# Token loads, condition and weight loads and the modulation products in one stage

## The diff under test

The separate load stage is gone. The modulation stage issues all loads: the four conditions first, counted on a semaphore of their own; then the four layers' weights, each with its own semaphore; then the constants and, last, the tokens, which only SyncE waits for, before it leaves the block. The exponential waits for the conditions alone, and TensorE waits for each layer's weights in front of that layer's products.

```diff
-def load_stage(nc, x_dram, xT, consts, dram):
-
-    with ExitStack() as ctx:
-        st = Stage(nc, ctx, "load")
-        loaded = st.sem("loaded")
-        names = list(consts)
-        block = ctx.enter_context(nc.Block())
-
-        @block.sync
-        def _(sp):
-            sp.dma_start(xT[:, :], x_dram).then_inc(loaded, 16)
-            for n in names:
-                sp.dma_start(consts[n][:, :], dram[n]).then_inc(loaded, 16)
-            sp.wait_ge(loaded, 16 * (1 + len(names)))
-
-
-def modulation_stage(nc, mod, dram):
+def modulation_stage(nc, mod, xT, consts, dram):
+
 
     with ExitStack() as ctx:
         st = Stage(nc, ctx, "mod")
@@
-        loaded, exped, stepped, multiplied = (st.sem(n) for n in ("loaded", "exped", "stepped", "multiplied"))
+        c_in, x_in, exped, stepped, multiplied = (st.sem(n) for n in ("c_in", "x_in", "exped", "stepped", "multiplied"))
+        w_in = [st.sem(f"w_in{n}") for n in range(4)]
+        names = list(consts)
         block = ctx.enter_context(nc.Block())
 
         @block.sync
         def _(sp):
             for n in range(4):
-                sp.dma_start(cT[:, n, :], dram[f"c{n}"]).then_inc(loaded, 16)
-                sp.dma_start(w[:, n, :], dram[f"wmod{n}"]).then_inc(loaded, 16)
+                sp.dma_start(cT[:, n, :], dram[f"c{n}"]).then_inc(c_in, 16)
+            for n in range(4):
+                sp.dma_start(w[:, n, :], dram[f"wmod{n}"]).then_inc(w_in[n], 16)
+            for n in names:
+                sp.dma_start(consts[n][:, :], dram[n]).then_inc(x_in, 16)
+            sp.dma_start(xT[:, :], dram["xT"]).then_inc(x_in, 16)
+            sp.wait_ge(x_in, 16 * (1 + len(names)))
 
         @block.scalar
         def _(act):
-            act.wait_ge(loaded, 128)
+            act.wait_ge(c_in, 64)
             act.activation(e[:, :, :], cT[:, :, :], ACT.Exp, scale=-1.0).then_inc(exped, 1)
 
         @block.tensor
         def _(pe):
             pe.wait_ge(stepped, 3)
             for n in range(4):
+                pe.wait_ge(w_in[n], 16)
                 for j in range(6):
                     mm = pe.matmul(ps[:, 6 * n + j, :], w[:, n, j * P:(j + 1) * P], silu[:, n, :],
                                    start=True, stop=True)
@@
-        load_stage(nc, dram["xT"], xT, consts, dram)
-        modulation_stage(nc, mod, dram)
+        modulation_stage(nc, mod, xT, consts, dram)
```

## The program it belongs to

```python
x = L0_attn_x
mod = (_silu(L0_c) @ L0_wmod).reshape(L0_c.shape[0], 6, 1, -1)
sa, ca, ga, sb, cb, gb = (mod[:, 0], mod[:, 1], mod[:, 2], mod[:, 3], mod[:, 4], mod[:, 5])
ga = (2 * (ga >= 0) - 1) * jnp.maximum(jnp.abs(ga), 0.25)
gb = (2 * (gb >= 0) - 1) * jnp.maximum(jnp.abs(gb), 0.25)
h = _layernorm(x, axis=-1) * (1 + ca) + sa
x = x + ga * _L0_attn_ref(h, L0_attn_Wq, L0_attn_Wk, L0_attn_Wv, L0_attn_Wo)
h = _layernorm(x, axis=-1) * (1 + cb) + sb
x = x + gb * _L0_ffn_ref(h, L0_ffn_gate_w, L0_ffn_Wg, L0_ffn_Wu, L0_ffn_Wd, L0_ffn_Sg, L0_ffn_Su, L0_ffn_Sd)
...
```

## The kernel as it stood

| what | us |
|---|---|
| median of 3 runs | 4090.01 |
| lowest, highest | 4081.82, 4091.16 |
| the profiled execution | 4091.1 |
| its span | 4089.2 |
| PE busy | 3259.5 (80%) |
| DVE busy | 2098.0 (51%) |
| ACT busy | 1556.0 (38%) |
| mean granted TensorE clock | 0.887 |

### Profiler output for the unedited kernel

How to read it: one execution, slowest core, us unless ns; L and a number is a source line. 1 busy time by engine, 2 the same in 40 slices (tenths; PEclk the granted TensorE clock), 3 DMA queues, 4 the chain that set the end, 5 groups by cost and what they waited for, 6 DMA issues and landing times. The chain is left out here.

```text
span 4089.2 us, 83429 instructions
## 1 busy us (share of the span) xinstructions
PE 3259.5 (80%) x32545; PEld 1839.6 (45%) x32545; DVE 2098.0 (51%) x4489; ACT 1556.0 (38%) x3101; POOL 842.6 (21%) x883
## 2 busy tenths in 40 slices
PE   4999558866999699958999997997488886699744
PEld 2555344532555344425555553442255552355433
DVE  2666462323444422235555553225699997466452
ACT  2444202213333322223433444336687783344410
POOL 1111006812110144422212111330100000211003
PEclk8999679976898799969999997998599998799857
DMA  2221015312221233322222211222200002222024
GB/s 80 66 52 44 7 33 173 45 30 58 57 56 33 73 97 95 96 48 40 46 46 37 49 18 50 70 67 84 66 12 7 12 7 84 70 59 57 21 57 107
DMA packets 256357, 226.02 MB, mean 55 GB/s; under 512 B 100762, under 2 KB 207012, under 8 KB 251716
## 3 DMA queue, kind: packets, MB, share of 16 engines
q1 hardware_dynamic: 242884, 210.67, 19.6%
q0 software_dynamic: 13120, 10.27, 1.9%
HBM read 161.03 MB, written 59.81 MB: 54 GB/s over the span
## 5 line engine op out<-in xcount | busy, mean ns | idle before, releaser
L632 ACT ACTIVATE att_prob<-att_slot 128x768 f32<-128x768 f32 (+1 forms) x384 | 284.0, 740 | 459.8 <-PE att_slot L525 315.2
L738 DVE TENSOR_REDUCE att_neg<-att_slot 128x6 f32<-128x768 f32 (+1 forms) x384 | 329.7, 861 | 239.8 <-PE att_slot L500 147.6
L1210 DVE TENSOR_REDUCE att_neg<-att_slot 128x6 f32<-128x768 f32 x256 | 244.7, 956 | 227.6 <-PE att_slot L1006 224.0
L1131 ACT ACTIVATE att_prob<-att_slot 128x768 f32<-128x768 f32 x256 | 207.6, 811 | 331.2 <-PE att_slot L1020 331.1
L2846 PE MATMUL e_g_ps<-main_hT,e_in_gate_w 128*128 (+1 forms) x528 | 269.7, 596 | 3.4 <-PEq L1827 2.2
L2858 PE MATMUL e_out_ps<-e_hid,e_in_down_w 128*128 128x512 f32 x528 | 266.6, 596 | 3.6 <-POOL e_hid L2892 3.6
L2892 POOL TENSOR_TENSOR e_hid<-e_mid,e_weight 128x512 f32<-128x512 f32 x128 | 161.9, 1265 | 230.4 <-PE e_out_ps L2858 137.3
L2905 DVE TENSOR_TENSOR e_mid<-e_act,e_u_ps 128x512 f32<-128x512 f32 x128 | 88.2, 689 | 229.9 <-PE e_u_ps L2849 221.1
L1726 DVE TENSOR_TENSOR ssm_moved<-ssm_kept,ssm_feed_ps 128x256 f32<-128x256 f32 x512 | 187.3, 402 | 8.2 <-PE ssm_feed_ps L1601 8.2
L1720 DVE SCALAR_TENSOR_TENSOR ssm_kept<-ssm_decay_ps,ssm_states 128x256 f32<-128x256 f32 x512 | 189.2, 406 | 1.5 <-DVE ssm_states L1731 0.8
L483 PE MATMUL att_slot<-att_mask_t,att_ident_b 128*128 128x256 bf16 x768 | 150.6, 278 | 44.4 <-DVE att_neg L738 38.1
(11 more groups left out here) (573 smaller groups left out, 6796.9 us busy)
## 6 DMA issues: line engine op xcount, KB each, us to landing
e_weight<-spread_rows SPq DMA_DIRECT2D x256, 128.0 KB, 3.0
stack_rows<-att_parts SPq DMA_DIRECT2D x192, 96.0 KB, 2.3
e_weight<-spread_rows SPq DMA_DIRECT2D x64, 256.0 KB, 3.3
att_qst<-stack_rows SPq DMA_DIRECT2D x96, 96.0 KB
att_kst<-stack_rows SPq DMA_DIRECT2D x96, 96.0 KB
att_qst<-stack_rows SPq DMA_DIRECT2D x96, 64.0 KB
att_kst<-stack_rows SPq DMA_DIRECT2D x96, 64.0 KB
diff_q<-att_parts SPq DMA_DIRECT2D x64, 96.0 KB, 1.9
```

The costliest lines, as they stand in the source:

```text
L632: act.activation(prob[(k // 2) % 2][:, 2 * (k % 2):2 * (k % 2) + 2, :], x[:, :, 0:SW], ACT.Exp, scale=SCALE).then_inc(sem("exped"), 1)
L738: dve.tensor_reduce(neg[:, 2 * k:2 * k + 2, :], x, AX.X, ALU.max, negate=True).then_inc(sem("maxed"), 1)
L1131: act.activation(prob[(k // 2) % 2][:, 2 * (k % 2):2 * (k % 2) + 2, :], slot_of("t", k)[:, :, 0:SW], ACT.Exp, scale=SCALE).then_inc(sem("e ...
L1210: dve.tensor_reduce(neg[:, :, k, :], x, AX.X, ALU.max, negate=True).then_inc(sem("maxed"), 1)
```

## Timing with the edit

Change in run time: -0.26%.

| what | before | after |
|---|---|---|
| median of 8 runs each, us | 4090.11 | 4078.34 |
| lowest, highest | 4081.82, 4092.31 | 4072.77, 4083.06 |
| span of the profiled execution | 4089.2 | 4078.9 |
| PE busy | 3259.5 | 3261.9 |
| mean granted TensorE clock | 0.887 | 0.884 |

The ratio after to before is 0.9974, with a 95% interval of [0.9963, 0.9985]. The medians stand 11.8 us apart; by the ratio the gain is 10.6 us, with 6.1 to 15.1 in the interval. The kernel became faster beyond the noise, and whether by more than 0.3% (12.3 us) the runs do not decide. The ratios and intervals in this document are not quotients of the two medians beside them and can differ from those by a few microseconds; both are given.

The account below looks back on a forecast made before the run. The prediction took a start-up chain that overlaps nothing as the bound: the norm starts at 19.6 instead of 31.72 us, so 4090.0 - 12.1 = 4077.9; the centre was set a little lower, at 4077.0, range 4069 to 4085.

Parts of the forecast that it names:

- nothing overlaps the start-up: Start of the kernel, loads to first norm: a chain that overlaps nothing, with the norm's first matmul at 31.72 us.
- the first norm would begin 12.1 us earlier: End of the modulation: products end at 17.4 us and the norm could begin at 19.6 instead of 31.72.
- shift as a block: Everything after the first norm: same work and dependencies, expected to move together by the 12.1 us saved.
- the granted clock of later stages: Later stages: their clock changes, not the shift, set the total, anywhere from 4073 to 4092 us; no chance stated.
- way to slower: Later stages: mean granted clock lower by 0.01 of 0.887 costs 37 us, total 4115; small chance, slower 0.04.
- The step of the exponential: Start of modulation: fourth condition leaves at about 2.2 us, takes 3.4 to land, exponential can start at 5.6.
- the predicted 7.0: Modulation products: start 1.39 us after the exponential, at 7.0 us instead of 19.12; first weights there at 6.2.
- The tokens are hidden: Token load, issued at about 5.5 us: lands at 14.6, some 2 us later behind weights, still before 19.6.
- the 0.3% line: Whole kernel, line at 4077.7 us: faster by over 0.3% 0.50, within 0.3% 0.46, slower 0.04.

## Looking back

### Why the prediction was right

The prediction said: nothing overlaps the start-up, the first norm would begin 12.1 us earlier, everything behind it would shift as a block, and the time would be 4077.0 us, 4069 to 4085. It is 4078.34. The mechanism was right. That the number came within 1.4 us is in part luck: the lead was 1.3 us larger than forecast, and single runs of the changed kernel spread over 10 us.

**The main cause of the measured outcome is that the first norm starts 13.42 us earlier** (18.30 instead of 31.72), because the exponential, the first step of the modulation, no longer waits for the tokens and the weights, and because the 2 MB of tokens land while the products run. That start carries over to the end. Seven kernels differ from the one before in this stage only; for each, the norm's start was read in the trace, and its lead divided by the span before (4089.2) gives the ratio that a pure shift would make:

| kernel | norm starts, us | lead, us | ratio by the shift | ratio measured, 95% interval |
|---|---|---|---|---|
| the change | 18.30 | 13.42 | 0.9967 | 0.9974 [0.9963, 0.9985] |
| tokens issued first | 23.96 | 7.76 | 0.9981 | 0.9981 [0.9968, 0.9994] |
| new order of loads, exponential waits for all weights | 24.93 | 6.79 | 0.9983 | 0.9991 [0.998, 1.0002] |
| stages merged, old order, exponential waits once for conditions and weights | 27.52 | 4.20 | 0.9990 | 0.9981 [0.9971, 0.999] |
| the same, but with five waits in front of the exponential | 28.67 | 3.05 | 0.9993 | 1.0002 [0.999, 1.0014] |
| exponential waits for the tokens too | 30.27 | 1.45 | 0.9996 | 0.9997 [0.9987, 1.0007] |
| products made five times | 59.73 | -28.01 | 1.0068 | 1.0071 [1.0048, 1.0094] |

All seven intervals hold the ratio by the shift, one at its very edge. Three of them also hold 1, so the leads of 6.79, 3.05 and 1.45 us are not seen in the totals by themselves; the weight lies on the 28 us of the last row and on the other three.

**The rival: the granted clock of later stages.** It accounts for much of the scatter around this line, some 4 us either way, and not for the line. In 31 runs of the kernel before, the four at a mean granted clock of 0.884 took 4092.45 to 4096.19 us, the three at 0.888 took 4079.35 to 4086.14: on average 12 us for 0.004. The prediction's way to slower, 37 us for 0.01, was thus of the right size (12 for 0.004 makes 30), but the shift did not lower the clock by more than runs scatter: the eight runs of the changed kernel had 0.884 to 0.887, 0.885 on average, the 31 before 0.886. Compared at the same clock of 0.884, the four runs of the changed kernel average 4080.7 and the four before 4094.3, 13.6 us apart, close to the lead of 13.42. The two groups were measured at different times, so this supports the shift and does not replace the runs above.

**The parts of the lead.** With the two stages merged and nothing else changed the lead was 4.20 us. The new order, with the exponential waiting for everything but the tokens, gave 6.79, and 1.3 us more were lost there to a table load that came late. Separate waits with the tokens and constants issued first gave 7.76, since the conditions then landed behind the tokens, in 6.0 us instead of 1.8. Only order and waits together give 13.42. The gain is one of both, and the barrier alone is under a third of it. These parts are read at the norm's start; the totals are too scattered to part them.

**The step of the exponential was mis-sized.** The prediction let the conditions take 3.4 us to land, the median of the four in the kernel before, where all but the first were issued behind a load of weights. The spread there, in the view of that tile, already held a smaller figure:

```profile
DMA to landing us min/median/max: 1.6/3.4/4.0
```

Issued first, on an empty queue, they took 1.8 us, and the exponential started at 3.77, not 5.6. Then a second wait took a part back: the vector work was done at 5.11 (4.88 + 0.23), and TensorE waited until 5.74 for the first weights, as its releaser in the trace says. The products started at 5.74 instead of the predicted 7.0: 1.3 us better, the whole difference between the 12.1 predicted and the 13.42 found.

**The tokens are hidden, as predicted.** 14.6 us, and up to 2 more for the weights ahead of them, was the forecast of their landing; they landed at 15.6, and SyncE waited 2.5 us more for the compute side.

**"Shift as a block" held only to a few microseconds.** In the trace of the changed kernel the lead of 13.42 us had shrunk to 12.66 by the end of the first norm. The vector engine's first subtractions there show where. Timeline of VectorE after, then before (start us, duration us):

```profile
20.39 0.69 DVE L246 TENSOR_TENSOR main_hT<-main_xT,n0a_mean 128x512 f32<-128x512 f32 x1 [1.99 <-PE n0a_mean L174]
22.09 0.69 DVE L246 TENSOR_TENSOR main_hT<-main_xT,n0a_mean 128x512 f32<-128x512 f32 x1 [1.02 <-PE n0a_mean L174]
23.80 0.69 DVE L246 TENSOR_TENSOR main_hT<-main_xT,n0a_mean 128x512 f32<-128x512 f32 x1 [1.02 <-PE n0a_mean L174]
24.75 0.69 DVE L246 TENSOR_TENSOR main_hT<-main_xT,n0a_mean 128x512 f32<-128x512 f32 x1 [0.26 <-PE n0a_mean L174]
```

```profile
33.80 0.69 DVE L253 TENSOR_TENSOR main_hT<-main_xT,n0a_mean 128x512 f32<-128x512 f32 x1 [1.99 <-PE n0a_mean L181]
35.50 0.69 DVE L253 TENSOR_TENSOR main_hT<-main_xT,n0a_mean 128x512 f32<-128x512 f32 x1 [1.02 <-PE n0a_mean L181]
36.47 0.69 DVE L253 TENSOR_TENSOR main_hT<-main_xT,n0a_mean 128x512 f32<-128x512 f32 x1 [0.28 <-PE n0a_mean L181]
```

TensorE delivers its first means every 1.70 us and then every 0.95. After the change two steps were slow, before it one, and that is the lost 0.76 us. The granted clock stands in the record as 1.00 on both sides of this step; the last section shows that the durations say otherwise. From the norm's first matmul to the first load of the attention, the eight kernels with a trace took 23.3 to 24.1 us, 23.32 before and 24.08 after; so this is a spread, of which the changed kernel's trace has the long end. Behind the norm the lead went from 12.66 up to 15.43 and down to 11.83, again in unchanged stages, and there the granted clock goes with it. The first attention with its output took 395.1 us before and 393.2 after (450.13 - 55.04 and 435.57 - 42.38), at a granted clock of 0.92 and 0.93. Over all eight traces the stretch took 395.1 and 395.3 us at 0.92, 391.1 to 393.2 at 0.93, 392.3 at 0.94, and 389.3 and 389.6 at 0.95. The line of that view for the kernel before (start and end, length, busy of PE, PEld, DVE, ACT and POOL, granted clock, DMA share, GB/s):

```profile
55.04:450.13 395.09, 333.21 (x4912) 197.32 (x4912) 226.78 (x421) 156.15 (x236) 68.03 (x72) 0.92 0.20 53
```

**The forecast by the 0.3% line.** It was called an even matter, 0.50 against 0.46, and so it came out: 11.8 us by the medians, 10.6 by the ratio, with the line at 12.3 inside the interval.

**What stays open.** Two kernels with the stages merged and the loads in the old order, one with five waits in front of the exponential and one with a single wait, differ by 1.15 us in their leads, but by 0.9981 to 1.0002 in their ratios, 8 to 9 us, with intervals that just touch. About half of this goes with the clock: at 0.886 the runs with five waits average 4084.8 us (three runs) and those with one wait 4081.0 (five runs), 3.9 apart. They ran at different times and on different chips, and the rest is unexplained. The total of a single variant is thus known to some 4 us, and the parts above are read from the traces, not from the totals. Why a later stage gets a higher or a lower clock in one run than in another is not shown either.

### What to carry to other kernels

At the start of this kernel nothing hid a wait, and a shift of the norm's start by 28.01 us reached the end whole within the noise. Where the trace of another kernel shows the same, issue first, on the empty queue, the small loads that open the longest chain, give them a semaphore of their own, and put last the large load that is needed last. Check in the trace that the large load lands before the chain ends; here it had 2.5 us to spare. And take the time to landing of a small load from its place in the queue: the same 8 KB took 1.8 us at the head and 6.0 behind the 2 MB of tokens. Look at its fastest and slowest case and not only at the median. And when runs of one kernel scatter, compare runs at the same granted clock: here 0.001 of it went with 3 us.

### What the runs showed of the hardware

- **Several waits in front of a ScalarE function put its table load behind them.** With one wait the table load ran at 0.75 us, hidden; with five or six it began only when the last of the loads had landed, at 9.65, 13.40 and 15.00, and its 1.28 us stood in the path. Two kernels with the stages merged and the same loads in the same order, one with a single wait for conditions and weights and one with five waits, start the exponential at 13.54 and 14.70. The Trainium skill, "ScalarE: Activation LUTs", section "What ACT_TABLE_LOAD costs", gives about 1283 ns for a table load; the traces agree, with 1.28 us.
- **The start of the kernel ran at the pace of the lower clock, while its record reads the higher one.** The 48 products of 16 columns took 10.43 us (217 ns each), and made five times over, 240 in a row took 51.36 us (214 ns each): they never became faster. The record gives a granted clock of 1.00 there, the 2.4 GHz level. But products of the same shape in the first routing stage of the kernel before took 214 ns each (13.69 us for 64) where the record reads 0.50, the 1.2 GHz level. The weight loads of 128 x 128 agree with that: a median of 333 ns in the products, 333 in the routing at 0.50, and 192 in a later expert stage, over which the record reads 1.00. The views of the five-fold products (their window, then the loads of their weights with min/median/max in ns), of the routing and of the expert stage:

```profile
6.00:58.00 52.00, 51.36 (x240) 51.28 (x240) 0.40 (x2) 0.00 (x0) 0.00 (x0) 1.00 0.16 61
L109 PEld LDWEIGHTS mod_ps<-mod_silu,mod_w x240: 289/333/338, 6.2 to 57.1; 128*128 128x128 f32 x120
...
452.00:468.00 16.00, 13.69 (x64) 13.58 (x64) 0.50 0.00 1
L1903 PEld LDWEIGHTS r_l_ps<-r_gate,main_hT x128: 288/333/338, 451.9 to 1370.9; 128*128 128x128 f32 x128
...
700.00:820.00 120.00, 34.84 (x300) 34.99 (x300) 1.00 0.35 44
L2327 PEld LDWEIGHTS e_d_ps<-e_down_w,e_hid x512: 186/192/193, 635.4 to 830.2; 128*128 128x128 f32 x171
```

  The first norm's matmuls behind the products began at the slow pace too, in all kernels, with weight loads of up to 0.34 us at first and of 0.19 later, under the same 1.00. So in these traces the pace at the start is to be read from durations; why the record reads 1.00 there is not shown.
